# A gated scan beside an LSTM: both halves of the state in one matmul, and a linear recurrence on VectorE in place of two products

### What is the reference?

```python
def step(carry, xw_t):                      # LSTM
    prev_h, prev_c = carry
    A = xw_t + prev_h @ Wh
    i, f, o = sigmoid(A[:, 0:H]), sigmoid(A[:, H:2*H]), sigmoid(A[:, 2*H:3*H])
    g = jnp.tanh(A[:, 3*H:4*H])
    next_c = f * prev_c + i * g
    next_h = o * jnp.tanh(next_c)
    return ((next_h, next_c), next_h)

def step(h, z_t):                           # scan; z is the LSTM's x + h
    gate = sigmoid(h @ Wh.T + z_t @ Wz.T + b)
    h_new = jnp.tanh(h * leak + gate * z_t)
    return (h_new, h_new)
...
x = x + L0(x, cond); x = x + L1(x, cond)    # L1: 2 shared units, 8 experts, top 2
x = x + L2(x, cond)                         # the LSTM
x = x + L3(cond, x)                         # the scan
```

### What was edited?

The scan's high and low halves lie side by side (s_both), and one matmul with 16 columns takes both. So each step has four matmuls with the low weights and four with the high ones, in place of twelve. The four high ones move behind the LSTM's o tiles, and one piece of fill moves ahead of those tiles. A new reduction on VectorE adds the two columns, and ScalarE takes its tanh from the sum. The two products that gave s_pre become one linear recurrence over pairs of elements, (z, z + leaked) by (0, tanh), whose second element is the gated sum; GpSimd makes z + leaked ahead of it, and leak is doubled. This recurrence stands after the low part of h on VectorE. The tanhs of the new scan state move to the start of ScalarE's next step, between the two gelus. The high half of z is made on ScalarE and no longer on VectorE. GpSimd's larger operations wait for the low part of h. x1 is made four steps earlier, and some fill pieces move between steps.

```diff
     -14: [("router",)],
-    0: [("up", 0, 0), ("up", 0, 1), ("up", 0, 2), ("up", 0, 3)],
-    2: [("up", 1, 0), ("up", 1, 1)],
-    3: [("up", 1, 2), ("up", 1, 3), ("up", 2, 0)],
-    4: [("up", 2, 1), ("down", 0, 0)],
+    -1: [("up", 0, 0, 0)],
+    0: [("up", 0, 0, 1), ("up", 0, 1), ("up", 0, 2), ("up", 0, 3)],
+    1: [("up", 1, 0)],
+    2: [("up", 1, 1)],
+    3: [("up", 1, 2), ("up", 1, 3), ("up", 2, 0), ("up", 2, 1, 0)],
+    4: [("up", 2, 1, 1), ("down", 0, 0)],
...
-X1_AT, X1_SPLIT_AT, LOGITS_AT, POW_AT, ROUTING_AT = -15, -14, -13, -10, -9
+X1_AT, X1_SPLIT_AT, LOGITS_AT, POW_AT, ROUTING_AT = -19, -15, -13, -10, -9
...
-Z_AFTER, SCAN_INPUTS_AFTER, Y_AFTER = PART, PART + 2, LAG + PART + 3
+Z_AFTER, SCAN_INPUTS_AFTER, Y_AFTER = PART, LAG, LAG + PART + 3
...  (GpSimd)
+            def add_leaked(scan):
+                add = s_add[:, scan // PART % 2, scan % PART].rearrange("p b k n -> p k b n")
+                pool.wait_ge(z_ready, scan // PART + 1)
+                pool.wait_ge(leaked_ready, scan + 1)
+                pool.tensor_tensor(add[:, :, :, 1], add[:, :, :, 0], leaked[:, :, :], ALU.add).then_inc(add_ready, 1)
...  (ScalarE)
+            def next_state(scan):
+                if not 0 <= scan < T:
+                    return
+                act.wait_ge(s_pre_done, scan + 1)
+                if scan < T - 1:
+                    act.activation(s_both[:, (scan + 1) % 2, :, 0, :], s_pre, ACT.Tanh, scale=0.5).then_inc(s_hi_ready, 1)
+                act.activation(s_hist[:, scan // PART % 2, :, scan % PART, :], s_pre, ACT.Tanh, scale=0.5)\
+                   .then_inc(s_hist_ready, 1)
...
+                gelu(s, 0)
+                next_state(scan - 1)
                 split_high(s)
-                scan = s - LAG
+                gelu(s, 1)
+                p = part_at(s, Z_AFTER)
+                if p is not None:
+                    wait(act, scan_in_done, p)
+                    act.wait_ge(z_ready, p + 1)
+                    act.activation(z_p[0][:, :, :], z_of[p % 2], ACT.Copy).then_inc(z_high, 1)
...  (VectorE)
                 if 0 <= scan < T:
-                    dve.wait_ge(s_sig, scan + 1)
-                    dve.scalar_tensor_tensor(out=gated[:, :, :], in0=s_gate[:, :, :], scalar=1.0,
-                                             in1=z[:, scan // PART % 2, :, scan % PART, :], op0=ALU.add,
-                                             op1=ALU.mult).then_inc(s_gated, 1)
+                    s_at = scan % PART * B
+                    dve.wait_ge(s_done, scan + 1)
+                    dve.tensor_reduce(s_sums[:, :].rearrange("p (o b) -> p o b", b=B),
+                                      scan_ps[:, :, :, s_at:s_at + B].rearrange("p a o b -> p o b a"), AX.X, ALU.add)\
+                       .then_inc(s_summed, 1)
                 route_step(s)
-                if 0 <= scan < T:
-                    dve.wait_ge(s_gated, scan + 1)
-                    dve.wait_ge(leaked_ready, scan + 1)
-                    dve.scalar_tensor_tensor(out=s_pre[:, :, :], in0=gated[:, :, :], scalar=0.5,
-                                             in1=leaked[:, :, :], op0=ALU.mult, op1=ALU.add).then_inc(s_pre_done, 1)
...  (behind the low part of h)
+                if 0 <= scan < T:
+                    dve.wait_ge(s_sig, scan + 1)
+                    dve.wait_ge(add_ready, scan + 1)
+                    dve.tensor_tensor_scan(out=s_links[:, :, :, :].rearrange("p b k n -> p (b k n)"),
+                                           data0=s_turn[:, :, :, :].rearrange("p b k n -> p (b k n)"),
+                                           data1=s_add[:, scan // PART % 2, scan % PART].rearrange("p b k n -> p (b k n)"),
+                                           initial=0.0, op0=ALU.mult, op1=ALU.add).then_inc(s_pre_done, 1)
...  (TensorE)
+                p = part_at(s, SCAN_INPUTS_AFTER)
+                if p is not None:
+                    scan_inputs(p)
                 if 0 <= scan < T:
                     s_at = scan % PART * B
                     pe.wait_ge(s_hi_ready, scan + 1)
                     for o in range(KD):
                         for k in range(KD):
-                            for w in leak_p:
-                                add(scan_ps[:, o, s_at:s_at + B], w[:, k, P * o:P * (o + 1)], s_hi[:, scan % 2, k, :])
-                    pe.wait_ge(s_lo_ready, scan + 1)
-                    for o in range(KD):
-                        for k in range(KD):
-                            ins = add(scan_ps[:, o, s_at:s_at + B], leak_p[0][:, k, P * o:P * (o + 1)],
-                                      s_lo[:, scan % 2, k, :])
-                    ins.then_inc(s_done, 1)
+                            add(scan_ps[:, 0, o, s_at:s_at + B], leak_p[1][:, k, P * o:P * (o + 1)],
+                                s_both[:, scan % 2, k, 0, :])
+                pieces = fill_pieces(s)
                 if 0 <= s < T:
+                    if p is None:
+                        fill(pieces[:1])
+                        pieces = pieces[1:]
                     pe.wait_ge(f_summed, s + 1)
...
-                fill(s)
+                if 0 <= scan < T:
+                    pe.wait_ge(s_lo_ready, scan + 1)
+                    for o in range(KD):
+                        for k in range(KD):
+                            ins = add(scan_ps[:, :, o, s_at:s_at + B], leak_p[0][:, k, P * o:P * (o + 1)],
+                                      s_both[:, scan % 2, k])
+                    ins.then_inc(s_done, 1)
+                fill(pieces)
```

More of the change, by code:

```diff
@@ L56 @@
     8: [("up", 4, 1), ("down", 3, 0), ("down", 3, 1)],
-    9: [("up", 5, 0), ("up", 5, 1)],
-    10: [("down", 4, 0), ("down", 4, 1), ("up", 6, 0)],
+    9: [("up", 5, 0), ("up", 5, 1), ("down", 4, 0)],
+    10: [("down", 4, 1), ("up", 6, 0)],
     11: [("up", 6, 1), ("down", 5, 0), ("down", 5, 1)],
@@ L65 @@
     18: [("turn",)],
-    20: [("gate", 0, 0), ("gate", 0, 1), ("gate", 0, 2)],
-    21: [("gate", 0, 3), ("gate", 0, 4), ("gate", 0, 5)],
-    22: [("gate", 0, 6), ("gate", 0, 7)],
+    20: [("gate", 0, 0), ("gate", 0, 1), ("gate", 0, 2), ("gate", 0, 3)],
+    21: [("gate", 0, 4), ("gate", 0, 5), ("gate", 0, 6)],
+    22: [("gate", 0, 7)],
 }
@@ L83 @@
 HID_LO_LATE_AT = {2: 6, 3: 8, 4: 9, 5: 10, 6: 12, 7: 13, 8: 14, 9: 16}
-X1_AT, X1_SPLIT_AT, LOGITS_AT, POW_AT, ROUTING_AT = -15, -14, -13, -10, -9
+X1_AT, X1_SPLIT_AT, LOGITS_AT, POW_AT, ROUTING_AT = -19, -15, -13, -10, -9
 X2_AT, X2_LOW_AT = 19, (19, 20)
-Z_AFTER, SCAN_INPUTS_AFTER, Y_AFTER = PART, PART + 2, LAG + PART + 3
+Z_AFTER, SCAN_INPUTS_AFTER, Y_AFTER = PART, LAG, LAG + PART + 3
 BEGIN, END = base(0) + X1_AT, T - PART + Y_AFTER
 FIRST = BEGIN - 1
-GLU_SPLIT_AT, GLU_DOWN_SPLIT_AT = (FIRST, BEGIN + 3), (-8, 3)
+GLU_SPLIT_AT, GLU_DOWN_SPLIT_AT = (FIRST, base(0) - 12), (-8, 3)
 UP_SPLIT_AT = (-10, -5, 2, 4, 6, 7, 9, 10)
@@ L208, in build @@
         h2 = sb("h2", [P, 2, KD, PART, B])
-        z = sb("z", [P, 2, KD, PART, B])
-        s_gate = sb("s_gate", [P, KD, B])
-        gated = sb("gated", [P, KD, B])
+        s_add = sb("s_add", [P, 2, PART, B, KD, 2])
+        s_turn = sb("s_turn", [P, B, KD, 2])
+        s_links = sb("s_links", [P, B, KD, 2])
+        z_of = [s_add[:, r, :, :, :, 0].rearrange("p t b k -> p k (t b)") for r in range(2)]
+        s_pre = s_links[:, :, :, 1].rearrange("p b k -> p k b")
         leaked = sb("leaked", [P, KD, B])
-        s_pre = sb("s_pre", [P, KD, B])
-        s_hi = sb("s_hi", [P, 2, KD, B], F16)
-        s_lo = sb("s_lo", [P, 2, KD, B], F16)
+        s_both = sb("s_both", [P, 2, KD, 2, B], F16)
+        s_sums = sb("s_sums", [P, KD * B])
         s_hist = sb("s_hist", [P, 2, KD, PART, B])
@@ L225, in build @@
         tok_ps = pb("tok_ps", [P, 512])
-        scan_ps = pb("scan_ps", [P, KD, PTOK])
+        scan_ps = pb("scan_ps", [P, 2, KD, PTOK])
         w_cond, w_gate, w_vecs, w_bias = sem("w_cond"), sem("w_gate"), sem("w_vecs"), sem("w_bias")
@@ L256, in build @@
         hi_ready, h2_ready, lo_ready = sem("hi_ready"), sem("h2_ready"), sem("lo_ready")
-        z_ready, z_split, scan_in_done = sem("z_ready"), sem("z_split"), sem("scan_in_done")
-        s_done, s_sig, s_gated, s_pre_done = sem("s_done"), sem("s_sig"), sem("s_gated"), sem("s_pre_done")
-        s_hi_ready, s_lo_ready, leaked_ready = sem("s_hi_ready"), sem("s_lo_ready"), sem("leaked_ready")
+        z_ready, z_high, z_split, scan_in_done = sem("z_ready"), sem("z_high"), sem("z_split"), sem("scan_in_done")
+        s_done, s_summed, s_sig, s_pre_done = sem("s_done"), sem("s_summed"), sem("s_sig"), sem("s_pre_done")
+        s_hi_ready, s_lo_ready = sem("s_hi_ready"), sem("s_lo_ready")
+        leaked_ready, add_ready = sem("leaked_ready"), sem("add_ready")
         s_hist_ready = sem("s_hist_ready")
@@ L348, in _ @@
             pool.memset(cell_gates[:, 0, 3 * HB:4 * HB], 0.0).then_inc(consts, 1)
+            pool.memset(s_turn[:, :, :, :], 0.0).then_inc(consts, 1)
             pool.wait_ge(chain, CH_STATE)
@@ L354, in _ @@
```

(102 more changed lines are left out.)

### What did one profiled run look like?

One profiled execution on the slowest core, in us unless ns is written; L12 is line 12 of the kernel. 1 busy time (PEld: TensorE's weight loads), 2 busy tenths in 40 slices (PEclk: granted clock), 3 DMA queues, 4 the chain that ended last, 5 costly groups with the idle time before them and its releaser, 6 DMA issues.

```text
span 1269.4 us, 81517 instructions
## 1 busy us (share of the span) xinstructions
PE 1217.5 (96%) x33812; PEld 1165.7 (92%) x33812; DVE 1135.6 (89%) x6833; ACT 702.2 (55%) x3780; POOL 382.7 (30%) x1300
## 2 busy tenths in 40 slices
PE   4899999999999999999999999999999999999984
PEld 4689999999999999999999999999999999999873
DVE  6889999999999999999999999999999999999863
ACT  4555555555555555555555555555555555555543
POOL 3112333333223333223333323233332233332222
PEclk8999999999999999999999999999999999999855
DMA  9000000000000000000000000000000000000000
GB/s 301 7 8 11 12 9 11 12 13 12 11 12 9 11 13 12 13 11 8 13 10 13 12 11 13 9 12 10 13 13 11 13 9 12 6 9 9 6 7 8
DMA packets 34627, 22.62 MB, mean 18 GB/s; under 512 B 19280, under 2 KB 33232, under 8 KB 34256
## 3 DMA queue, kind: packets, MB, share of 16 engines
q1 hardware_dynamic: 33024, 17.31, 4.7%
q10 hardware_dynamic: 1232, 0.10, 0.1%
HBM read 13.20 MB, written 4.19 MB: 14 GB/s over the span
## 4 chain that ended last, share of the span: by engine, by line
PE 91%; DVE 5%; issue 2%; ACT 1%; POOL 1%; DMA 1%; ACTq 0%; POOLq 0%; DVEq 0%
PE fo_ps L787 20%; PE up_ps L787 20%; PE ig_ps L787 20%; PE tok_ps L787 17%; PE scan_ps L787 14%; DVE gate_sums L714 1%; DVE moe_sum L611 1%; DMA router_bias<-router_b_dram 1%; PE tok_ps L868 0%; DVE gated L741 0%; DVE s_pre L748 0%; DVE parts L731 0%; ACT cell_gates L472 0%; DVE h_both L756 0%; DVE hid_lo L636 0%
## 5 line engine op out<-in xcount | busy, mean ns | idle before, releaser
L416 POOL TENSOR_TENSOR s_lo<-s_hist,s_hi 128x16 f16<-128x16 f32 x511 | 128.8, 252 | 791.8 <-ACT s_hist L489 791.7
L472 ACT ACTIVATE cell_gates<-gate_sums 128x48 f32<-128x48 f32 x512 | 125.1, 244 | 307.0 <-DVE gate_sums L714 306.9
L787 PE MATMUL fo_ps<-h_both,Wh_lo 128*128 128x8 f16 x4096 | 251.6, 167 | 15.1 <-DVE h_both L756 12.7
L787 PE MATMUL fo_ps<-h_both,Wh_hi 128*128 128x16 f16 x4096 | 250.5, 169 | 0.0
L714 DVE TENSOR_REDUCE gate_sums<-fo_ps 128x16 f32<-128x32 f32 x1024 | 190.4, 186 | 56.7 <-PE fo_ps L787 49.3
L787 PEld LDWEIGHTS fo_ps<-h_both,Wh_lo 128*128 128x128 f16 x4096 | 192.1, 96 | 44.7 <-DVE h_both L756 19.5
L787 PE MATMUL up_ps<-x_hi,W1e_hi 128*128 128x128 f16 x1024 | 194.2, 220 | 2.1 <-DVE hid_hi L625 1.7
L787 PE MATMUL up_ps<-x_hi,W1e_lo 128*128 128x128 f16 x1024 | 193.9, 220 | 0.0
L787 PE MATMUL up_ps<-x_lo,W1e_hi 128*128 128x128 f16 x1024 | 193.9, 220 | 0.0
L481 ACT ACTIVATE cell_gates<-gate_sums 128x16 f32<-128x16 f32 x512 | 111.3, 217 | 148.5 <-DVE gate_sums L714 148.5
L787 PE MATMUL ig_ps<-h_both,Wh_hi 128*128 128x16 f16 x4096 | 176.5, 169 | 0.0
(11 more groups left out here) (164 smaller groups left out, 4613.7 us busy)
## 6 DMA issues: line engine op xcount, KB each, us to landing
x_in<-x_dram SPq DMA_DIRECT2D x32, 128.0 KB, 2.5
out_dram<-y SPq DMA_DIRECT2D x64, 64.0 KB, 1.9
W1e_sb<-W1e_dram SPq DMA_DIRECT2D x4, 512.0 KB, 9.0
W2e_sb<-W2e_dram SPq DMA_DIRECT2D x4, 512.0 KB, 8.8
w_sb<-w_dram SPq DMA_DIRECT2D x3, 512.0 KB, 8.4
Wx_sb<-Wx_dram SPq DMA_DIRECT2D x1, 1024.0 KB, 10.0
Wh_sb<-Wh_dram SPq DMA_DIRECT2D x1, 1024.0 KB, 11.1
gateW<-L_W_dram SPq DMA_DIRECT2D x2, 256.0 KB, 3.3
```

The lines of the kernel that those rows point to most:

```text
L416: pool.tensor_tensor(s_lo[:, (scan + 1) % 2], was, s_hi[:, (scan + 1) % 2], ALU.subtract)\
L472: act.activation(now[:, 0:3 * HB], gate_sums[:, s % 2, 0:3 * HB], ACT.Tanh, scale=0.5 / SCALE)\
L787: return mm(to, w, a, start=start, stop=True, skip_group_check=True)
```

### How long did it take before?

| what | value |
|---|---|
| median of 3 runs | 1267.96 us |
| the profiled execution | 1271.16 us, span 1269.4 us |
| TensorE matmul busy | 1217.5 us (96%) |
| VectorE busy | 1135.6 us (89%) |
| ScalarE busy | 702.2 us (55%) |
| GpSimd busy | 382.7 us (30%) |
| granted TensorE clock, mean | 0.968 |

### What happened to the run time?

New time over old: 1.0284, so slower.

The changed kernel takes 1303.99 us (median of 4, 1303.54 to 1305.59) beside 1267.93 us for the kernel before: ratio 1.0284, 95% interval 1.0271 to 1.0298, slower by 36 us. The prediction was 1257 us in a range of 1236 to 1279 us.

A forecast was written before the change was run, and what follows sets the result against it. Two close limits were taken to bound the kernel: TensorE, 96% busy, and the LSTM's cell loop at 2.29 us. 1268 - 19 + 11 gave about 1260 us, less for heavy-fill steps 1257 us, range 1236 to 1279 us.

The forecast's parts named there:

- second limit: LSTM cell loop, beside TensorE busy for 96% of the span: 2.29 us from one h_both row to the next, mean step 2.327 us.
- TensorE's four matmuls: Four of twelve scan matmuls leave each step: TensorE regains 51 us in all, of which the cell loop returns at most 19 us.
- the eleven steps of the scan alone: Steps at the kernel's end: two operations are traded for two, costing or gaining about nothing.
- The 3 us more: Steps where fill is heaviest: a little less time, taking the forecast from about 1260 us to 1257 us.
- The recurrence's length: New VectorE recurrence over 32 elements, with no row to read it from: estimated at 0.2 to 0.25 us.
- The recurrence's slot on VectorE: Recurrence ahead of the next step's first reduction: delay of some 0.03 us in about 375 steps, giving back 11 us.
- The step that failed: Recurrence priced by its delay to VectorE's next first reduction, 11 us; ScalarE was said to have room.
- The other side that was named: Recurrence delays both reductions 0.1 us, or scan state behind ScalarE's gelu stalls TensorE: 2.36 us step, 1284 us; slower 0.29.

### Why was the prediction wrong?

The main cause: the recurrence, put behind the low part of h on VectorE, delivers its result about 0.2 us too late, and ScalarE, which takes its work in a fixed order, keeps other work waiting behind it. With the recurrence moved ahead of the low part of h and nothing else altered, the kernel took 1265.0 us in place of 1304.0 us, 3 us less than the kernel before.

- **What bounds the kernel.** The prediction put the LSTM's cell loop, at 2.29 us of a 2.327 us step, beside TensorE as second limit. That there are two limits held: lost time showed up as delay of this loop. Its length was read wrongly. Steps of 2.25 us stand in the trace of the kernel before too (h at 710.42 and at 712.67 us), and with the recurrence ahead of the low part of h about half of all steps are so short. In the step of 2.29 us TensorE's first matmul of the cell started 0.28 us after h, and in that of 2.25 us 0.24 us.
- **TensorE's four matmuls, at most 19 us of the 51 us.** At the head of the step the gain came out at that size: with the recurrence ahead, h to the second reduction took 1.067 us, and 1.104 before, 0.037 x 511 = 19 us. That the two agree is luck, as the bound of 19 us was the distance to the 2.29 us, which is no limit. And 0.018 us a step went again between products and cell state: the o tiles, most of them now behind a piece of fill, start 0.39 us behind the last matmul for i and g, and 0.33 us before. The two ends of the kernel took 4 us more in the profiled run, 1.6 us of them in the eleven steps of the scan alone (1.76 us each, 1.61 before), which were put at about nothing. By the medians only 3 us of gain were left. The 3 us more that were taken off for the steps with the heaviest fill are shown by no row and no run.
- **The recurrence's length.** Estimated at 0.2 to 0.25 us, measured 218 ns, beside 193 ns for a product of as many elements. The Trainium skill ("DVE: opcode table, instruction layouts, handler registers and perf-mode slots", Datapath and trigger behaviour) says that this operation runs at half throughput; the 25 ns more are in line with it.
- **The recurrence's slot on VectorE, 11 us.** The size held: with the recurrence moved ahead and a second, unread one put in that slot, the kernel took 1276.6 us, 11.6 us more than without the second one. That is luck, as the path was another than forecast. The forecast was that the step's first reduction starts late and the cell with it. It does start later (0.916 in place of 0.868 us after h), but the gap before the second reduction takes up two thirds of that (0.167 in place of 0.199 us). The 0.016 us that are left lie nearly all in one of sixteen steps, in which TensorE comes later to the cell (its last matmul for i and g 1.13 in place of 0.84 us after h; the next step gets 0.1 us of it back). Another step loses 0.11 us between products and cell state, and TensorE waits there for GpSimd's low half of x, 5.3 us in 30 steps, a wait that is absent without the unread recurrence. Why the slot moves these two steps stays open.
- **The step that failed: what waits for the recurrence.** The sum priced it as time on VectorE alone and said that ScalarE has room. ScalarE's free time was no help, since its order was what counted: first gelu, tanhs of the new scan state, second gelu. It stood idle for the recurrence 194 us in all, 47 us of them in 180 steps with the second gelu next in line and its input already there. The late gelu made hid_lo, the low half of the expert's hidden values, late, and hid_lo held VectorE when the cell's products were due, by about 0.1 us in six of sixteen steps. With the second gelu put ahead of the scan state, that part of the step went from 0.315 back to 0.279 us and the kernel to 1292.6 us. By the Trainium skill ("PSUM — Partial Sum Buffer", Engine vs sequencer instructions) the queues of ScalarE, VectorE and GpSimd are strict FIFO. The trace agrees: the second gelu started at 711.19 us, although the first, with the same input, had started at 710.28 us.
- **The other side that was named.** It had the scan state late behind the gelu, and TensorE stalled, for 1284 us. The engine was right and the order reversed: the gelu was late behind the scan state. TensorE's wait for that state is real (the first scan matmul starts typically 0.10 us behind the last one for i and g, 0.025 before), but with the scan's low-weight matmuls alone moved behind the o tiles the kernel took 1304.5 us, no gain.

Settled by runs: the place of the recurrence makes up the whole loss; 11.6 us of it is the slot, 27.4 us the late result. With the second gelu ahead of the scan state and the scan's low-weight matmuls behind the o tiles, and the recurrence still late, the kernel took 1288.1 us, 16 us less. In that kernel the time from the second reduction to the cell state is back at the level with the recurrence ahead (0.783 and 0.780 us, 0.842 in the changed kernel), and what is still lost lies between h and the second reduction (1.103 and 1.067 us). How much of that is fill behind the late scan state, the slot or the wait for GpSimd was not separated by a run.

### What carries over to other kernels?

On an engine with a fixed order, price a moved operation by the time at which its result arrives and by all that stands behind its reader in the reader's queue, and not by its own 0.2 us: room on the reader, as a share of the span, says nothing of that. Where two operations compete for one place behind a producer, look for the gap that one of them has to wait out anyway; the other is nearly free in it. Read the length of a loop from the steps in which it alone sets the pace: here 2.25 us, and not the 2.29 us of a step in which TensorE still came late. Where two limits lie this close, count on the smaller gain alone.

### What was not expected of the hardware?

Between the write of h (line 790) and its low part, which reads it, VectorE took 0.2 us from start to start in the changed kernel (710.39 to 710.60 us), while the two independent writes of h (lines 788 and 790) start 0.09 us apart (710.30 and 710.39 us). A 218 ns recurrence in between moved the low part by only 0.02 us.

Short waits of TensorE do not show in its busy time. With the same matmuls the busy time was 1227.1 us in the changed kernel and 1192.6 us with the recurrence ahead; the difference of 34.5 us is nearly that of the spans (1302.1 and 1263.3 us, 38.8 us).
